# A Gram matrix kept as three blocks and built from host-transposed weights

## The diff under test

`V1T` gets memory of its own and is loaded by one DMA from an array that the host lays out: transposed weights with the bias as column 0. The transposes and the copies are gone. The product for G takes 129 columns for the first chunk (the bias column and block 00) and 257 for the second (also 10 and 11). `keep_gram` keeps three blocks, the mixed one doubled, in nine smaller operations in place of seven. `gram_product` uses them in the order (e,c) = (0,0), (1,0), (1,1): 9 matmuls for a graph in place of 12. The scratch memory for dynamic DMAs is set to 512.

```diff
-        gram_hi = sb("gram_hi", [P, DC, D], F32R)
+        gram_hi = sb("gram_hi", [P, 3, P], F32R)
+        V1T = sb("v1_turned", [P, HIDDEN[2], D + 1])
-        V1T = late[:, 4 * N + DC * 2 * D - HIDDEN[2] * (D + 1):].rearrange("p (k d) -> p k d", d=D + 1)
...
                     sp.dma_start(w_up[2][1][:, :, :].bitcast(F32), chunked(whole["V1"])).then_inc(*v1_loaded.step("w"))
+                    if it == 1:
+                        sp.dma_start(V1T[:, :, :], v1_turned).then_inc(v1T_loaded, 16)
...
-                    for e in range(DC):
-                        pe.wait_ge(*dve_agg.at(it, (2, s, e)))
-                        for c in range(DC):
-                            bank = work_bank(("gram", s, c))
-                            if e == 0:
-                                pe.wait_ge(*bank_read(it, ("gram", s, c)))
-                            for n, (w, a) in enumerate(PARTS):
-                                last = pe.matmul(bank[:, :], (gram_hi, gram_lo)[w][:, e, c * P:(c + 1) * P], AGS[s][a][:, e, :],
-                                                 start=e == 0 and n == 0, stop=e == DC - 1 and n == 2)
-                            if e == DC - 1:
-                                last.then_inc(*pe_gram.step((s, c)))
+                    for block, (e, c) in enumerate(((0, 0), (1, 0), (1, 1))):
+                        if c == 0:
+                            pe.wait_ge(*dve_agg.at(it, (2, s, e)))
+                        bank = work_bank(("gram", s, c))
+                        if e == c:
+                            pe.wait_ge(*bank_read(it, ("gram", s, c)))
+                        for n, (w, a) in enumerate(PARTS):
+                            last = pe.matmul(bank[:, :], (gram_hi, gram_lo)[w][:, block, :], AGS[s][a][:, e, :],
+                                             start=e == c and n == 0, stop=e == 1 and n == 2)
+                        if e == 1:
+                            last.then_inc(*pe_gram.step((s, c)))
...
-                    pe.wait_ge(*v1_loaded.at(1, "w"))
-                    for b in range(NB):
-                        bank = work_bank(("v1T", b))
-                        pe.wait_ge(*bank_read(1, ("v1T", b)))
-                        for k in range(2):
-                            for c in range(DC):
-                                cols = slice((2 * b + k) * P, (2 * b + k + 1) * P)
-                                last = pe.transpose(bank[:, k * D + c * P:k * D + (c + 1) * P],
-                                                    v1_whole[:, c, cols], ident[:, :])
-                        last.then_inc(*v1T_in_psum.step(b))
+                    pe.wait_ge(v1T_loaded, 16)
                     for c in range(DC):
                         bank = work_bank(("v1_gram", c))
                         pe.wait_ge(*bank_read(1, ("v1_gram", c)))
+                        n = 1 + (c + 1) * P
                         for k in range(HIDDEN[2]):
-                            if c == 0 and k % 2 == 0:
-                                pe.wait_ge(*v1T_kept.at(1, k // 2))
-                            last = pe.matmul(bank[:, 0:D + 1], V1T[:, k, c * P:(c + 1) * P], V1T[:, k, :],
+                            last = pe.matmul(bank[:, 0:n], V1T[:, k, 1 + c * P:1 + (c + 1) * P], V1T[:, k, 0:n],
                                              start=k == 0, stop=k == HIDDEN[2] - 1)
...
-                        act.wait_ge(*dve_hid.at(1, (1, 1, HIDDEN[1] - 1)))
-                        act.activation(V1T[:, :, D], b_up[2][:, :], ACT.Copy)
-                        for b in range(NB):
-                            act.wait_ge(*v1T_in_psum.at(1, b))
-                            act.activation(V1T[:, 2 * b:2 * b + 2, 0:D],
-                                           work_bank(("v1T", b))[:, :].rearrange("p (k d) -> p k d", d=D),
-                                           ACT.Copy).then_inc(*v1T_kept.step(b))
...
-                        dve.tensor_copy(gram_hi[:, c, :], bank[:, 0:D]).then_inc(*gram_kept.step(2 * c))
+                    dve.tensor_scalar(gram_hi[:, 1, :], banks_of[1][:, 1:1 + P], 2.0, None, ALU.mult
+                                      ).then_inc(*gram_kept.step(2))
...
-    nc = _bacc.Bacc("TRN2", target_bir_lowering=False, num_devices=CORES)
+    nc = _bacc.Bacc("TRN2", target_bir_lowering=False, num_devices=CORES, dynamic_dma_scratch_size=512)
...
+    v1 = _np.asarray(inputs["L2_gnn_W1"]).T.reshape(HIDDEN[2], P, D)
+    c1 = _np.asarray(inputs["L2_gnn_b1"]).reshape(HIDDEN[2], P, 1)
+    given["v1_turned"] = _np.ascontiguousarray(_np.concatenate([c1, v1], axis=2).transpose(1, 0, 2))
```

More of the change, by code:

```diff
@@ L134, with build @@
 N_ROWS = 4 * D + 2
-def build(nc, x, adj, Wq, Wk, Wv, Wo, W1, W2, V1, V2, W_self, W_neigh, columns, rows, out):
+def build(nc, x, adj, Wq, Wk, Wv, Wo, W1, W2, V1, V2, W_self, W_neigh, columns, rows, v1_turned, out):
     ctx = ExitStack()
@@ L229, in build @@
         w_down_lo = {1: sb("w2_lo", [P, HIDDEN[1], D], F32R), 2: sb("v2_lo", [P, HIDDEN[2], D], F32R)}
-        gram_lo = sb("gram_lo", [P, DC, D], F32R)
+        gram_lo = sb("gram_lo", [P, DC, D], F32R)[:, :, :].rearrange("p c (a q) -> p (c a) q", q=P)[:, 0:3, :]
         HI = [sb(f"hid_hi{n}", [P, N], F32R)[:, :] for n in range(3)]
@@ L278, in build @@
         consts_made = once("identity_and_constants_made")
+        v1T_loaded = once("v1_turned_loaded")
         gram_in_psum = once("gram_in_psum")
@@ L321, in build @@
         pool_down = {1: signal("w2_lo_made", ["w"]), 2: signal("v2_lo_made", range(2))}
-        v1T_in_psum = signal("v1T_in_psum", range(NB))
-        v1T_kept = signal("v1T_kept", range(NB))
-        gram_kept = signal("gram_kept", range(7))
+        gram_kept = signal("gram_kept", range(9))
         spilled = [signal(f"spilled{w}", [(s, 1) for s in SLOTS], 16, ahead=[(s, 0) for s in SLOTS]) for w in range(2)]
@@ L453, in build @@
         work += work_hid(1, 0) + work_agg(1, 1) + work_hid(1, 1)
-        work += [(("v1T", b), v1T_kept, b) for b in range(NB)] + [(("v1_gram", c), gram_kept, 5 + c) for c in range(DC)]
+        work += [(("v1_gram", c), gram_kept, (6, 8)[c]) for c in range(DC)]
         work += work_agg(2, 0) + work_gram(0) + work_agg(2, 1)[:1] + work_ms(0) + work_agg(2, 1)[1:]
@@ L471, in ran @@
         def ran(it, key):
-            if key[0] in ("v1T", "v1_gram"):
+            if key[0] == "v1_gram":
                 return it == 1
@@ L500, in build @@
         qkv_lo_dram = nc.dram_tensor("w_qkv_lo_part", (P, 3, DC, D), F32).ap()
-        gram_lo_dram = nc.dram_tensor("gram_lo_part", (P, DC, D), F32).ap()
+        gram_lo_dram = nc.dram_tensor("gram_lo_part", (P, 3, P), F32).ap()
         def chunked(w):
@@ L586, in _ @@
                         sp.wait_ge(gram_spilled, 16)
-                        sp.dma_start(gram_lo[:, :, :].bitcast(F32), gram_lo_dram).then_inc(gram_reloaded, 16)
+                        sp.dma_start(gram_lo.bitcast(F32), gram_lo_dram).then_inc(gram_reloaded, 16)
                     for s in SLOTS if it < PAIRS else ():
@@ L592, in _ @@
                     if it == 1:
-                        sp.wait_ge(*gram_kept.at(1, 6))
-                        sp.dma_start(gram_lo_dram, gram_lo[:, :, :].bitcast(F32)).then_inc(gram_spilled, 16)
+                        sp.wait_ge(*gram_kept.at(1, 8))
+                        sp.dma_start(gram_lo_dram, gram_lo.bitcast(F32)).then_inc(gram_spilled, 16)
                         sp.wait_ge(gram_in_psum, DC)
@@ L766, in gram_product @@
                         if it == 1:
-                            pe.wait_ge(*gram_kept.at(1, 6))
+                            pe.wait_ge(*gram_kept.at(1, 8))
                         else:
                             pe.wait_ge(gram_reloaded, 16)
-                    for e in range(DC):
-                        pe.wait_ge(*dve_agg.at(it, (2, s, e)))
-                        for c in range(DC):
-                            bank = work_bank(("gram", s, c))
-                            if e == 0:
-                                pe.wait_ge(*bank_read(it, ("gram", s, c)))
-                            for n, (w, a) in enumerate(PARTS):
-                                last = pe.matmul(bank[:, :], (gram_hi, gram_lo)[w][:, e, c * P:(c + 1) * P], AGS[s][a][:, e, :],
-                                                 start=e == 0 and n == 0, stop=e == DC - 1 and n == 2)
-                            if e == DC - 1:
-                                last.then_inc(*pe_gram.step((s, c)))
+                    for block, (e, c) in enumerate(((0, 0), (1, 0), (1, 1))):
[9 more added lines that the diff above has]
+                            last.then_inc(*pe_gram.step((s, c)))
                 def mean_square(it, s):
@@ L1437, in keep_gram @@
                 def keep_gram():
-                    for c in range(DC):
-                        bank = work_bank(("v1_gram", c))
-                        dve.wait_ge(gram_in_psum, c + 1)
-                        dve.tensor_copy(gram_hi[:, c, :], bank[:, 0:D]).then_inc(*gram_kept.step(2 * c))
```

(21 more changed lines are left out.)

## The program it belongs to

```python
N, D, H2, RMS_EPS = 512, 256, 1024, 1e-6
agg = epsilon * x + adjacency @ x                         # 512 x 256 for a graph
h = agg @ W1 + b1                                         # 512 x 1024
var = mean(square(h), axis=-1, keepdims=True)
h = silu(h * rsqrt(var + RMS_EPS) * rms_weight)
out = h @ W2 + b2
```

## Where the time went without the edit

| | us |
|---|---|
| time, median of 3 runs (lowest, highest) | 550.74 (550.05, 552.34) |
| the profiled execution's own time | 549.94 |
| its span, slowest core (7) | 547.8 |
| spans of the other cores | 520.5 to 546.8 |
| TensorE busy | 500.1 (91%) |
| VectorE busy | 373.8 (68%) |
| ScalarE busy | 304.6 (56%) |
| GpSimd busy | 116.9 (21%) |

### One profiled run, no edit

How to read it: one execution, slowest core, us unless ns; L and a number is a source line. 1 busy time by engine, 2 the same in 40 slices (tenths; PEclk the granted TensorE clock), 3 DMA queues, 4 the chain that set the end, 5 groups by cost and what they waited for, 6 DMA issues and landing times.

```text
span 547.8 us, 8505 instructions; the slowest of 8 cores (520.5 to 547.8 us)
## 1 busy us (share of the span) xinstructions
PE 500.1 (91%) x3031; PEld 398.0 (73%) x3031; DVE 373.8 (68%) x852; ACT 304.6 (56%) x621; POOL 116.9 (21%) x105
## 2 busy tenths in 40 slices
PE   4849999999989999999989899999998999999990
PEld 4648666665879887889869666667587887789870
DVE  1538767777466753668865977776739775549876
ACT  2428888975154313746384778887634332644652
POOL 1331001002044450101324730000128351001101
PEclk8868888888888889999998888888888889999996
DMA  7689295933400010003166628280130000000002
GB/s 227 196 245 266 79 260 184 236 97 99 172 0 2 1 59 0 1 2 97 38 159 165 177 77 200 78 223 2 35 101 1 0 1 0 1 1 1 1 0 77
DMA packets 28120, 48.78 MB, mean 89 GB/s; under 512 B 2032, under 2 KB 12272, under 8 KB 28016
## 3 DMA queue, kind: packets, MB, share of 16 engines
q1 hardware_dynamic: 28080, 48.26, 32.1%
HBM read 36.72 MB, written 14.68 MB: 94 GB/s over the span
## 4 chain that ended last, share of the span: by engine, by line
PE 77%; DVE 11%; DMA 4%; issue 3%; ACT 3%; POOL 1%; SPq 1%; POOLq 0%; DVEq 0%; ACTq 0%
PE bank L756 13%; PE bank L897 11%; PE bank L733 8%; PE bank L929 8%; PE bank L886 7%; PE bank L712 6%; PE bank L635 4%; PE bank L814 3%; PE bank L697 3%; PE bank L715 3%; DMA pT<-in_adj 2%; DVE xn L1333 2%; PE bank L682 2%; PE bank L778 2%; PE bank L850 2%
## 5 line engine op out<-in xcount | busy, mean ns | idle before, releaser
L1507 DVE CUSTOM_DVE_ANT_0 masked<-bank,mask 128x512 f32<-128x512 f32 x128 | 85.6, 686 | 41.5 <-PE bank L886 38.4
L1157 ACT ACTIVATE probs<-masked,nmax 128x512 f32<-128x512 f32 x128 | 91.6, 716 | 14.4 <-DVE nmax L1507 14.0
L897 PE MATMUL bank<-ident,probs 128*128 128x128 f32 x512 | 89.2, 305 | 2.8 <-ACT probs L1157 2.0
L897 PEld LDWEIGHTS bank<-ident,probs 128*128 128x128 f32 x512 | 69.8, 153 | 19.4 <-issue 7.5
L1674 POOL TENSOR_SCALAR ve<-mv 128x4 f32<-128x4 f32 x20 | 4.8, 242 | 294.9 <-DVE mv L1320 294.9
L886 PE MATMUL bank<-stk 128*128 128x512 f32 x128 | 67.2, 527 | 0.3 <-DVE nmax L1507 0.2
L1394 DVE TENSOR_TENSOR hid_lo<-hid_z_cat,hid_hi 128x512 fp32r<-128x512 f32 x48 | 39.9, 837 | 33.4 <-ACT hid_z_cat L1066 28.0
L1149 ACT ACTIVATE pT<-bank 128x512 f32<-128x512 f32 x80 | 46.8, 585 | 15.1 <-PE bank L897 15.0
L929 PE MATMUL bank<-pT,vn 128*32 128x256 f32 x512 | 46.2, 444 | 2.4 <-DVE ag L1541 2.4
L886 PEld LDWEIGHTS bank<-stk 128*128 128x128 f32 x128 | 27.5, 216 | 26.1 <-DVE nmax L1507 22.2
L712 PE MATMUL bank<-adjT,stk 128*128 128x512 f32 x128 | 37.4, 440 | 5.2 <-issue 5.2
(11 more groups left out here) (170 smaller groups left out, 1155.6 us busy)
## 6 DMA issues: line engine op xcount, KB each, us to landing
stk<-qk_parts SPq DMA_DIRECT2D x64, 256.0 KB, 6.8
qk_parts<-pT SPq DMA_DIRECT2D x8, 512.0 KB, 4.1
qk_parts<-xn SPq DMA_DIRECT2D x8, 512.0 KB, 3.6
v_lo<-whole_V SPq DMA_DIRECT2D x4, 1024.0 KB, 9.0
res<-in_x SPq DMA_DIRECT2D x4, 512.0 KB, 3.7
probs<-in_adj SPq DMA_DIRECT2D x2, 1024.0 KB, 10.9
pT<-in_adj SPq DMA_DIRECT2D x2, 1024.0 KB, 10.1
w_lo<-whole_W SPq DMA_DIRECT2D x3, 512.0 KB, 6.4
```

Of the source, the lines that this page charges most:

```text
L897: last = pe.transpose(bank[:, k * P:(k + 1) * P], PR[:, t % PROBS, k * P:(k + 1) * P], ident[:, :])
L1157: act.activation(PR[:, i % PROBS, :], SM[:, i % MASKED, :], ACT.Exp, scale=-1.0, bias=NMAX[:, i % MASKED:i % MASKED + 1], accum_out=RS[:, ...
L1507: dve.tensor_tensor_reduce(SM[:, i % MASKED, :], banks[4 + i % SCORE_BANKS][:, :], MASK[s][:, b, :], -float(HD) ** -0.5, 3.0e38, ALU.add, ...
```

## On the chip

New time over old: 0.9919, so faster.

| | before | after |
|---|---|---|
| time, median of 8 runs each, us | 550.75 | 546.02 |
| lowest to highest | 550.05 to 552.34 | 545.42 to 548.01 |
| ratio | | 0.9919 (95%: 0.9899 to 0.9939) |
| span of the slowest core in the profiled execution | 547.8 (core 7) | 543.5 (core 0) |

The kernel is 4.7 us faster, by 0.8%. The rows of after are those of core 0, whose mean granted clock (0.875) is near that of core 7 before (0.866). First the page's busy times, then the chain of waits from 168 to 210 us (start us, us, what), which answers to the earlier trace rows.

A forecast was written before the change was run, and what follows sets the result against it. TensorE was taken to bound the kernel from 181.76 to 202 us; 4.2 + 1.5 = 5.7 us saved at this core's clock, some 5 us at full clock, gave 545.3 us, between 541.5 and 549.0.

The forecast's parts named there:

- slot 0: Product with G, first graph of a pair: three fewer matmuls count nothing, since the next neighbour sums wait for VectorE's chain.
- The transposes and the narrower product for G: TensorE's list before layer 3's neighbour sums, first pair: 2.10 us of transposes and 2.1 us of columns go, 4.2 us whole.
- VectorE's splitting of G: Beside the product for G: it ended early enough that the 4.2 us should come through whole.
- Slot 1: Product with G, second graph of each pair: directly in the chain, so three fewer matmuls save 0.8 and 0.7 us.
- The sum: Whole run: 4.2 + 1.5 = 5.7 us saved at the clock of the profiled core.
- some 5 us at full clock: Whole run: the saving of 5.7 us at the profiled core's clock would be some 5 us at full clock.
- The added load: 1 MB loaded during the first pair's attention, tens of microseconds before use: no visible cost.
- The way to a slower result: Clock: denser matmuls lengthen reduced-clock stretches by a quarter or so, run ends near 554 us; slower by over 0.5%: 0.04.

## Looking back

### Why the prediction was right, but for slot 0 and the clock

The kernel became 4.7 us faster (550.75 to 546.02); 545.3 us were predicted, with a range of 541.5 to 549.0. The main cause is work that left TensorE's list between the second layer and the third of the first pair of graphs, where TensorE ran without a gap: the stretch of the Gram matrix shrank from 10.71 to 6.52 us on cores at the same reduced clock.

- **The transposes and the narrower product for G were to give 4.2 us, whole.** They gave 4.19 us, the transposes 2.1 and the columns 2.1. Each half was also shown by itself at full clock: with weights from the host alone the stretch took 7.09 us, with the symmetric form alone 7.16, with both 5.40, against 8.85 before. That VectorE's splitting of G would not hold up anything was right; it ended at 189.34 us, ahead of the first result of the neighbour sums (191.18) and of the product with G.
- **Slot 1 was to give 0.8 and 0.7 us.** It gave 0.70 and 0.73 us, one product after another in the chain.
- **Slot 0 was to bring nothing.** This step failed for the first pair. The prediction said that the next neighbour sums wait for VectorE's split of x, and that this hangs on the neighbour sums before. The first half is right: the matmuls taken away bring nothing in the second pair (5.15 and 5.17 us). But VectorE's chain also hangs on GpSimd. GpSimd's splitting of V1 and V2 stands behind the statistics of the second layer, which come from matmuls ahead of the change, and did not move, while TensorE and what hangs on it moved 4 us ahead; so VectorE's normalising (1.37 to 2.18 us) and its split of x (1.64 to 2.42 us) came to lie beside GpSimd's operations. The stretch of slot 0 grew from 3.88 to 4.67 us: a loss of 0.8 us. At full clock the same stretch grew from 4.3 to 6.58 us. With only two of GpSimd's operations put some 6 us later it took 3.44 us on all eight cores, so 3.1 us of it is this meeting, and that is shown. It is also less than the 4.3 us of the kernel before, so part of the meeting was there before the change. At the reduced clock the move was not run; there the cause rests on the same overlap in the timeline. The Trainium skill, "GPSIMD Engine Reference", section "Key points", states that GpSimd shares its SBUF interfaces with VectorE and contends with VectorE's instructions in a 2-port mode or with two SBUF inputs; the trace agrees, the split of x with its two SBUF inputs taking 1.22 us alone and 2.42 beside GpSimd.
- **The sum was 5.7 us "at the clock of this core, and some 5 us at full clock".** The lower figure was the nearer one. The stretch at 0.81 ended near 205 us in both kernels, although the work was 4 us further on; so the same matmuls behind slot 0 took 8.86 us in place of 8.38 (0.5 us given back), and the time at full clock up to the next reduced stretch shrank from 79.2 to 75.9 us. What is saved inside such a stretch comes back at the rate of full clock: the lead of 4.19 - 0.79 = 3.4 us should shrink by 3.4 x 0.19 = 0.6 us, an estimate near the 0.5 measured. This rests on the two traces; a run made to test it (48 more matmuls in that place) met no reduced clock there and settled nothing. With GpSimd's two operations later, two cores had such a stretch from about 27 to 186 us: some 159 us again, with its end in the middle of the product for G. So the end keeps a distance from the start and not a place in the program, and why stays open. The Trainium skill, "TensorE: Matmul & The Clock Gate", Part 1, tells of a limiter that takes a die to 13/16 of the clock with three busy cores and holds it while the load lasts. The 0.81 agrees with it; its end does not, as the clock rose near 205 us with TensorE busy 2.00 of 2.00 us, nor does the whole die, as cores 2 and 3 of the kernel before had the 0.81 (mean clock 0.921 and 0.929) and cores 0 and 1 did not (0.986 and 0.976). Here the measurement decides.
- **"Some 5 us at full clock" failed.** There the change gave 0.4%, or 2.3 us (0.07 to 0.79%), as slot 0's loss grew to 2.3 us and the clock fell at its wait on five cores. That 545.3 us came so near is in part luck: the reduced clock of this chip kept the loss of slot 0 at 0.8 us.
- **The added load was to cost nothing.** No wait on it shows: the product for G starts straight behind the last matmul of layer 2 (181.35 us).
- **The way to a slower result, longer stretches at reduced clock,** did not happen: both stayed at some 161 us. Its price was also worked out wrongly: a quarter of the 27 us between cores 7 and 0 is 6.8 us, and on top of 545.3 us that makes 552 us, not 554.

With the loss of 0.8 and the 0.5 us of the clock, 5.7 us become some 4.4, beside 4.3 in the spans of the slowest cores and 4.7 in the times. Against the 5.4 us by which 545.3 lay below 550.7 the forecast was 0.7 us too high, and the two missed parts, 1.3 us together, are more than that; the rest is within the interval of the ratio, about 1.1 us either way.

### What to carry to other kernels

When work leaves the engine that sets the pace, ask which operations of the other engines do not move with it and what they will then lie beside: here the most costly effect of the change was GpSimd work that had cost less while TensorE came 4 us later. Where a hole is labelled "issue", look in the timeline for the operation that ends just ahead of it. And with two clock levels in a run, take what is saved in a reduced stretch at the rate of full clock, if the traces show that the stretch keeps its length. A saving measured at one clock need not hold at the other: the same change gave 0.8% on the first chip and 0.4% at full clock, and with two GpSimd operations moved its stretches were 5.8 us shorter than before instead of 2.7.

### What the runs showed of the hardware

- Two operations of VectorE nearly stood still beside a GpSimd operation of two SBUF inputs: the split of x took 1.22 us alone and 2.40 to 2.42 us with GpSimd at work for some 1.3 us of it, and four normalising operations 1.37 us alone and 3.70 us with 2.42 us of GpSimd over them. The excess (1.2 and 2.3 us) is close to the overlap (1.3 and 2.4 us).
- The granted clock of 0.81 came in two stretches of some 161 us each, on core 7 of the kernel before and on core 0 of the changed one. The first ran from near 44 us, in the attention of the first pair, and both ended while TensorE was fully busy. In the runs of the experiments most cores did not show it; where two cores did, with GpSimd's two operations later, it lasted some 159 us from about 27 us, with 0.50 for a part of it.
- A wait of 2.7 us in a dense part was followed by a clock of 0.50 (1.2 GHz) from 190 to 192 us on core 3, with means of 0.82 in the slices on either side, and the six records of the product of slot 0 that followed took 2.93 us, against 1.65 with GpSimd's operations moved. All eight cores had this wait (2.60 to 2.68 us), and five show such a fall (means of 0.83 to 0.91 from 184 to 204 us); cores 1, 4 and 5 kept 1.00.
